# Rope's rotated half by DMAs that exchange even and odd partitions, and four probs buffers, in a fused sink-attention, routed-expert and window-attention kernel

### What is the reference?

```python
H, KV, DH = (16, 4, 64)
WINDOW = 128
def _apply_rope(x, sin, cos):
    x1, x2 = (x[..., ::2], x[..., 1::2])
    out = jnp.stack([x1 * cos - x2 * sin, x1 * sin + x2 * cos], axis=-1)
    return out.reshape(x.shape)
h = _rmsnorm(x, attn_norm_w)
qkv = h @ qkv_w + qkv_b
...
q = _apply_rope(q, sin, cos)
k = _apply_rope(k, sin, cos)
...
logits = jnp.einsum('bhqd,bhkd->bhqk', q, k) / math.sqrt(DH)
mask = (j > i) | (i - j > WINDOW)
logits = jnp.where(mask, -jnp.inf, logits)
lse = jax.nn.logsumexp(logits, axis=-1, keepdims=True)
denom_log = jnp.logaddexp(lse, attn_sink.reshape(1, H, 1, 1))
attn = jnp.exp(logits - denom_log)
y = jnp.einsum('bhqk,bhkd->bhqd', attn, v)
x = x + (y @ proj_w + proj_b)
...
```

### Which lines change?

In six points. (1) The rotated weights, their ten products per batch and their bias go. ScalarE copies each product with its bias out of PSUM into one of three row buffers, SyncE issues two DMAs that write its odd partitions to the even ones of `rope_b` and the reverse, and VectorE multiplies `rope_b` by a sin table that carries the sign, two chunks behind the multiply by cos. (2) `probs` has four buffers (two of them also hold rope rows), and the maxima run two pairs ahead. (3) The rope slots are six and run on over batches. (4) The four banks take four chunks in turn. (5) The late weight loads are issued by ScalarE at the start of the phase, and the experts' loads by SyncE after the last exchange of the first batch. (6) The last take-out and the projection of the third block of a batch, with its addition, move past the end of the pairs.

```diff
--- before
+++ after
@@ -40,7 +40,7 @@
 KDUP = 4
-ROPES = 5
+ROPES = 6
 LIN_ONE = 1.0001
@@ -205,28 +205,19 @@
                                     sink[:, 8 * up + 4 * half:8 * up + 4 * half + 4])
-            link(dve.tensor_scalar(qkb[0:QCH, 0, :], qkb[0:QCH, 0, :], DH ** -0.5, None, ALU.mult))
-            s = qkb[:, 0, :].rearrange("c (e t) -> c e t", t=2)
-            d = qkb[:, 1, :].rearrange("c (e t) -> c e t", t=2)
-            dve.tensor_scalar(d[:, :, 0], s[:, :, 1], -1.0, None, ALU.mult)
-            dve.tensor_copy(d[:, :, 1], s[:, :, 0]).then_inc(ready, 1)
-            s = g.w_qk[:, :, :].rearrange("p c (e t) -> p c e t", t=2)
-            d = g.w_rot[:, :, :].rearrange("p c (e t) -> p c e t", t=2)
-            dve.tensor_scalar(d[:, :, :, 0], s[:, :, :, 1], -1.0, None, ALU.mult)
-            dve.tensor_copy(d[:, :, :, 1], s[:, :, :, 0])
+            link(dve.tensor_scalar(qkb[0:QCH, :], qkb[0:QCH, :], DH ** -0.5, None, ALU.mult))
+            dve.sem_inc(ready, 1)
             link(dve.tensor_scalar(g.neg_sink[:, :], g.row[:, a:b], -1.0, None, ALU.mult))
             dve.wait_ge(spread, 1)
-            dve.tensor_copy(g.qk_bias[:, :], banks[0][:, 0:2 * NCH]).then_inc(kept, 1)
+            dve.tensor_copy(g.qk_bias[:, :], banks[0][:, 0:NCH]).then_inc(kept, 1)
             pe.wait_ge(ready, 1)
-            for v in range(2):
-                last_turn = pe.transpose(banks[0][:, v * NCH:(v + 1) * NCH], qkb[:, v, :], ident[0:NCH, 0:NCH])
-            last_turn.then_inc(spread, 1)
+            pe.transpose(banks[0][:, 0:NCH], qkb[:, :], ident[0:NCH, 0:NCH]).then_inc(spread, 1)
@@ -270,14 +261,17 @@
-    def load_rest(sp):
+    def load_late(act):
         for dst, src in late:
-            sp.dma_start(dst, src).then_inc(loaded_late, 16)
+            act.dma_start(dst, src).then_inc(loaded_late, 16)
+    def load_last(sp):
         for dst, src in last:
-    return load_rest, later
+    return (load_late, load_last), later
@@ -358,7 +352,7 @@
         rope_b = sb("rope_b", [P, ROPES, SEQ])
-        probs = sb("probs", [P, 2, 2, 2 * P])
+        probs = sb("probs", [P, 4, 2, 2 * P])
@@ -378,13 +372,18 @@
+        QK = 3
+        qk_rows = (hn[:, :, :].rearrange("p i d -> p (i d)"), probs[:, 2].rearrange("p h k -> p (h k)"),
+                   probs[:, 3].rearrange("p h k -> p (h k)"))
         KCH = NCH - QCH
         normed, hT_turned, hT_ready = S(tag + "_normed"), S(tag + "_hT_turned"), S(tag + "_hT")
-        qk_made, roped_parts, lowered = S(tag + "_qk"), S(tag + "_rope_parts"), S(tag + "_lowered")
+        qk_made, lowered = S(tag + "_qk"), S(tag + "_lowered")
+        qk_out, cos_made, sin_made = S(tag + "_qk_out"), S(tag + "_cos_made"), S(tag + "_sin_made")
+        swapped = [S(f"{tag}_swapped{i}") for i in range(QK)]
         rope_summed, rope_rounded = S(tag + "_rope_summed"), S(tag + "_rope_rounded")
@@ -394,7 +393,14 @@
         centred, u_made = S(tag + "_centred"), S(tag + "_u_made")
-        qk_banks = (scores[0:2], scores[2:4])
+        def qk_bank(k):
+            return scores[(k + 2) % 4]
+        def swaps(n):
+            return 32 * (n // QK + 1)
         v_banks = turned
@@ -448,12 +454,21 @@
                 def add_parts(b, k):
-                    dve.wait_ge(roped_parts, b * NCH + k + 1)
+                    dve.wait_ge(sin_made, b * NCH + k + 1)
                     if k - 1 not in VECTOR_SUMS and k:
                         dve.wait_ge(rope_summed, b * NCH + k)
-                    at = rope_a[:, k % ROPES, :]
-                    dve.tensor_tensor(at, at, rope_b[:, k % ROPES, :], ALU.add).then_inc(rope_summed, 1)
+                    slot = (b * NCH + k) % ROPES
+                    at = rope_a[:, slot, :]
+                    dve.tensor_tensor(at, at, rope_b[:, slot, :], ALU.add).then_inc(rope_summed, 1)
+                def by_sin(b, k):
+                    n = b * NCH + k
+                    dve.wait_ge(swapped[n % QK], swaps(n))
+                    at = rope_b[:, n % ROPES, :]
+                    dve.tensor_tensor(at, at, c.sin, ALU.mult).then_inc(sin_made, 1)
+                    if k in VECTOR_SUMS:
+                        add_parts(b, k)
@@ -467,23 +482,24 @@
-                    add_parts(b, NCH - 1)
+                    by_sin(b, NCH - 2)
+                    by_sin(b, NCH - 1)
                     if tail is not None:
                     for k, ch in enumerate(ORDER):
-                        dve.wait_ge(qk_made, b * NCH + k + 1)
-                        if k >= ROPES:
-                            dve.wait_ge(lowered, b * NCH + k - ROPES + 1)
-                        ba, bb = qk_banks[k % 2]
-                        dve.scalar_tensor_tensor(rope_a[:, k % ROPES, :], ba[:, :], g.qk_bias[:, ch:ch + 1], c.cos,
-                                                 ALU.add, ALU.mult)
-                        dve.scalar_tensor_tensor(rope_b[:, k % ROPES, :], bb[:, :], g.qk_bias[:, NCH + ch:NCH + ch + 1], c.sin,
-                                                 ALU.add, ALU.mult).then_inc(roped_parts, 1)
-                        if k in VECTOR_SUMS and k < NCH - 1:
-                            add_parts(b, k)
+                        n = b * NCH + k
+                        dve.wait_ge(qk_out, n + 1)
+                        if n >= ROPES:
+                            dve.wait_ge(lowered, n - ROPES + 1)
+                        dve.scalar_tensor_tensor(rope_a[:, n % ROPES, :], qk_bank(k)[:, :], g.qk_bias[:, ch:ch + 1], c.cos,
+                                                 ALU.add, ALU.mult).then_inc(cos_made, 1)
+                        if k >= 2:
+                            by_sin(b, k - 2)
+                        if k == 1 and tail is not None:
+                            add_proj(tail, EARLY - 1)
                         if k in VALUES_ADDED:
@@ -509,13 +525,13 @@
                         dve.wait_ge(scored, b * NM + n // 2 + 1)
-                        if n >= 2:
-                            dve.wait_ge(p_turned, b * NP + n - 1)
+                        if n >= 4:
+                            dve.wait_ge(p_turned, b * NP + n - 3)
                         w = keys(blk)
                             col = 4 * k + half + 2 * h
-                            last = dve.tensor_tensor_reduce(out=probs[:, n % 2, h, 0:w], in0=scores[n % 4][:, h * w:(h + 1) * w], in1=mask,
+                            last = dve.tensor_tensor_reduce(out=probs[:, n % 4, h, 0:w], in0=scores[n % 4][:, h * w:(h + 1) * w], in1=mask,
                                                             scale=-1.0, scalar=3.0e38, op0=ALU.add, op1=ALU.min,
@@ -550,18 +566,19 @@
                     row_max(0)
+                    row_max(1)
                     for n in range(NP + 2):
-                        if n + 1 < NP:
-                            row_max(n + 1)
+                        if n == 0:
+                            rope_rest(b, b - 1 if b else None)
+                        if n + 2 < NP:
+                            row_max(n + 2)
                         if 0 <= n - 1 < NP and not by_scalar(n - 1):
                             copy_probs(n - 1)
-                        if n == 0:
-                            rope_rest(b, b - 1 if b else None)
                         if n % PAIRS == PAIRS - 1:
                             scales(n // PAIRS - 1)
-                        if n > 2 * PAIRS and n % PAIRS == 1 and n // PAIRS - 2 < EARLY:
+                        if n > 2 * PAIRS and n % PAIRS == 1 and n // PAIRS - 2 < EARLY - 1:
                             add_proj(b, n // PAIRS - 2)
@@ -576,14 +593,21 @@
                 pairs(NB - 1, True)
+                add_proj(NB - 1, EARLY - 1)
                 for j in range(2 * EARLY, NH):
             def _(sp):
-                if beside is not None:
-                    beside(sp)
+                for n in range(NB * NCH):
+                    sp.wait_ge(qk_out, n + 1)
+                    if n >= ROPES:
+                        sp.wait_ge(rope_summed, n - ROPES + 1)
+                    for odd in range(2):
+                        sp.dma_start(rope_b[odd::2, n % ROPES, :], qk_rows[n % QK][1 - odd::2, :]).then_inc(swapped[n % QK], 16)
+                    if n == NCH - 1 and beside is not None:
+                        beside[1](sp)
@@ -591,15 +615,16 @@
                     high, part = (k_high[:, k, :], k_low[:, k, :]) if k < KCH else (q_high[:, k - KCH, :], q_low[:, k - KCH, :])
-                    pool.tensor_tensor(part, rope_a[:, k % ROPES, :], high, ALU.subtract).then_inc(lowered, 1)
+                    pool.tensor_tensor(part, rope_a[:, (b * NCH + k) % ROPES, :], high, ALU.subtract).then_inc(lowered, 1)
-                            pool.wait_ge(roped_parts, b * NCH + k + 1)
-                            at = rope_a[:, k % ROPES, :]
-                            pool.tensor_tensor(at, at, rope_b[:, k % ROPES, :], ALU.add).then_inc(rope_summed, 1)
+                            pool.wait_ge(sin_made, b * NCH + k + 1)
```

(81 more changed lines are left out.)

### What did one profiled run look like?

How to read it: one execution, slowest core, us unless ns; L and a number is a source line. 1 busy time by engine, 2 the same in 40 slices (tenths; PEclk the granted TensorE clock), 3 DMA queues, 4 the chain that set the end, 5 groups by cost and what they waited for, 6 DMA issues and landing times. The chain is left out here.

```text
span 1682.3 us, 31009 instructions
## 1 busy us (share of the span) xinstructions
PE 1199.6 (71%) x9041; PEld 818.8 (49%) x9044; DVE 1082.1 (64%) x3914; ACT 791.4 (47%) x2297; POOL 662.0 (39%) x746
## 2 busy tenths in 40 slices
PE   3798989892578707878787775798989873788500
PEld 1475757572366503646464543465656552466300
DVE  4777777766645436777768645777777767555322
ACT  1555656552445305757576631655555652444200
POOL 0714141400277556464744002522232300577475
PEclk9798999995599957989898987898989995799855
DMA  3500000000033810010100000000000000244622
GB/s 105 191 2 1 2 1 2 1 2 25 21 98 99 76 33 22 17 26 15 26 14 14 1 0 1 1 2 2 2 1 2 2 5 22 54 99 97 58 53 65
DMA packets 59900, 52.91 MB, mean 31 GB/s; under 512 B 13426, under 2 KB 51956, under 8 KB 59764
## 3 DMA queue, kind: packets, MB, share of 16 engines
q0 software_dynamic: 10240, 20.99, 7.9%
q1 hardware_dynamic: 47588, 29.16, 5.9%
q10 hardware_dynamic: 1936, 1.07, 0.2%
HBM read 33.36 MB, written 15.73 MB: 29 GB/s over the span
## 5 line engine op out<-in xcount | busy, mean ns | idle before, releaser
L649 ACT ACTIVATE f_probs<-f_probs,f_neg_max 128x256 f32<-128x256 f32 (+1 forms) x512 | 241.2, 472 | 103.3 <-DVE f_neg_max L518 101.2
L518 DVE CUSTOM_DVE_ANT_0 f_probs<-bank,const_bf 128x256 f32<-128x256 f32 (+1 forms) x512 | 176.1, 386 | 78.6 <-PE bank L793 78.1
L1133 POOL DMA_INDIRECT f_tile_rows<-rows,f_tile_tokens x192 | 183.5, 956 | 51.6 <-issue 50.5
L793 PE MATMUL bank<-const,f_probs 128*128 128x128 f32 x896 | 160.3, 298 | 59.9 <-ACT f_probs L649 58.6
L613 POOL COPY f_spread<-f_scale 128x1024 f32<-128x1024 f32 x32 | 33.3, 1040 | 396.9 <-DVE f_scale L550 396.9
L793 PEld LDWEIGHTS bank<-const,f_probs 128*128 128x128 f32 x896 | 100.5, 147 | 103.4 <-ACT f_probs L649 90.1
L1217 DVE COPY f_tile_actT<-bank 128x128 f32<-128x128 f32 x192 | 55.9, 291 | 137.4 <-PE bank L1181 136.1
L1176 PE MATMUL bank<-w_up,f_tile_rowsT 128*128 x384 | 135.3, 436 | 0.1
L528 DVE COPY f_probs_T<-bank 128x512 f32<-128x512 f32 (+1 forms) x192 | 119.2, 621 | 20.2 <-PE bank L812 17.0
L812 PE MATMUL bank<-f_probs_T,f_v 128*64 128x128 f32 x1792 | 128.5, 285 | 0.0
L1201 ACT ACTIVATE f_tile_rowsT<-bank,col 128x128 f32<-128x128 f32 x192 | 70.5, 367 | 121.5 <-PE bank L1169 118.0
(11 more groups left out here) (285 smaller groups left out, 3006.7 us busy)
## 6 DMA issues: line engine op xcount, KB each, us to landing
expert_rows<-f_tile_y SPq DMA_DIRECT2D x192, 64.0 KB
w_up<-in_L_ffn_W_up SPq DMA_DIRECT2D x2, 2048.0 KB, 11.7
f_tile_rows<-rows,f_tile_tokens POOLq DMA_INDIRECT x192, 2.8
rows<-f_rms_rows SPq DMA_DIRECT2D x8, 256.0 KB, 2.5
l_own_a<-l_dup SPq DMA_DIRECT2D x16, 128.0 KB, 2.4
l_fetched_rows<-expert_rows,l_slots POOLq DMA_INDIRECT x64, 2.5
f_c_rows<-expert_rows,route_slot POOLq DMA_INDIRECT x64, 2.5
out_dram<-x SPq DMA_DIRECT2D x1, 1024.0 KB, 5.1
```

Source lines behind the costliest of these rows:

```text
L518: last = dve.tensor_tensor_reduce(out=probs[:, n % 2, h, 0:w], in0=scores[n % 4][:, h * w:(h + 1) * w], in1=mask, scale=-1.0, scalar=3.0e3 ...
L649: last = act.activation(probs[:, n % 2, h, 0:w], probs[:, n % 2, h, 0:w], ACT.Exp, scale=-1.0, bias=neg[:, blk, col:col + 1], accum_out=su ...
L793: last = pe.transpose(turned[n % 2][:, at:at + P], probs[:, n % 2, h, j * P:(j + 1) * P], ident)
L1133: pool.indirect_dma_start(out=rows[:, j, :], out_offset=None, in_=g.rows_dram, in_offset=bass.IndirectOffsetOnAxis(ap=idx[:, j:j + 1], axi ...
```

### How long did it take before?

| what | value |
|---|---|
| time, median of 3 | 1680.63 us (1680.13 to 1686.27) |
| profiled execution | 1684.06 us |
| its span in the profile | 1682.3 us |
| mean granted TensorE clock | 0.853 |
| TensorE matmul busy | 1199.6 us, 71% |
| VectorE busy | 1082.1 us, 64% |
| ScalarE busy | 791.4 us, 47% |
| GpSimd busy | 662.0 us, 39% |

### What did the forecast say?

The prediction took GpSimd and VectorE to pace the rope stages and TensorE to be nearly full in the pairs apart from its waits for exponentials. Terms +28 - 30 + 13 = +11 us gave about 1690 us, range 1652 to 1722.

### Did it help?

Run time went up by 1.6%.

The changed kernel takes 1709.38 us (1707.76 to 1710.07, median of 4) against 1680.38 us (1678.96 to 1686.27, also of 4) of the kernel before: a ratio of 1.0164, 95% interval 1.0139 to 1.0190, or 29 us slower. The profiled execution took 1707.76 us (span 1705.9), that of before 1684.06 (span 1682.3), so the two traces differ by 23.6 us; the other 5 us are the distance of these two executions from their medians.

What follows compares the result with a forecast made beforehand.

Steps and rivals of the forecast that it cites:

- The opening: Before batch 0: late loads issued by ScalarE ahead of its scaling of hT, +14 us, less 1 us for unmade rotated weights.
- The pairs: 32 head pairs per batch: four probs buffers and earlier maxima halve TensorE's 59.9 us wait for the exponentials, -30 us.
- The rope stages: Ten rope chunks opening each of eight batches, paced by GpSimd and VectorE: +3.5 us a batch, +28 us.
- the exclusion: Rope stage: VectorE's SBUF-only multiply by sin takes 1.67 us beside GpSimd, 0.69 alone; ten add about 7 us, half perhaps hidden.
- The DMA itself: Rope stage: the exchange lands in about 3 us, three row buffers carry one chunk per 1.5 us; it doesn't bind.
- The strongest case for a faster kernel: VectorE and GpSimd hardly disturb each other, rope stages hold or shorten, pairs give back 40 us: 1650 us; faster 0.36.

### Why was the prediction wrong in size?

The forecast was slower, by 11 us, to 1691 (given as 1690); measured was 29 us slower, 1709.4. The side, given 0.50, and the wide range (1652 to 1722) held, the size did not. It was a sum of three terms.

- **The opening, forecast +13 us.** The late weight loads moved to ScalarE ahead of its scaling of hT, which every rope product of the first batch reads. hT came at 43.7 us instead of 29.6, as forecast, the first multiply by cos 13.2 us later, and nothing recovered it: with those loads issued by SyncE behind the first batch's exchanges, the kernel took 1694.5 us, 14.9 less. This step was right, within the spread of that kernel's times (1688.8 to 1698.1).
- **The pairs, forecast -30 us** from four probs buffers and maxima two pairs ahead. With two buffers and one pair ahead in the changed kernel, it took 1734.8 us, 25.4 more, and its eight batches were 31.6 us longer in the trace. Mechanism and size held. TensorE's wait for the exponentials fell by only 15 us from the kernel before (59.9 to 44.5). Against the changed kernel with two buffers (66.2) it fell by 22, and with the rope stages mended it was 26.6, so a part of this wait goes with the rope stages and not with the buffers.
- **The rope stages, forecast +28 us. This is the step that failed.** The eight batches together became 8.3 us longer in the trace although the pairs gave back 31.6, so the rope stages lost about 40 us, 5 a batch, and by the timed runs 47 (20.3 + 26.9). The forecast saw one cause, the exclusion of VectorE's and GpSimd's operations between SBUF tiles, and gave it 3.5 us a batch. It exists: with the multiply by sin reading PSUM, its mean fell from 964 to 740 ns, GpSimd's q subtraction from 1475 to 1260 ns, and the time by 20.3 us, of which 15 lie in the batches (1.9 each). So that term was somewhat over-sized. The larger cause was not in the sum at all: the order.
- **The order.** The exchange needs time to land, so the multiply by sin runs two chunks behind the multiply by cos. Before, VectorE finished the first chunk while it waited for the second chunk's product. Now that wait, 3.73 us, is idle. The multiplies by sin and the sums of the first two chunks, and the next chunks' multiplies by cos, heap up behind it, and GpSimd's first sum starts 12.4 us into the stage instead of 7.1. GpSimd paces the stage and ends 7 us later, and the next scores wait 72.9 us in the whole kernel, nearly all for it (11.9 before, and not for GpSimd). With the multiply by sin out of PSUM and directly behind the multiply by cos, and ScalarE's rounding one chunk behind instead of three, the kernel took 1662.1 us, 26.9 less than with the lag. GpSimd's first sum then started after 8.8 us instead of 12.1. In one and the same batch its last subtraction ended 34.2 us into the stage in the changed kernel, 32.5 with the multiply by sin out of PSUM, 27.8 with the lag gone too, and 27.2 before. Of the rest of the late start, 1.0 us is the projection that moved to the stage's start: with it back in the pairs, GpSimd's first subtraction came that much earlier. The DMA itself, landing in 2.0 us, was forecast not to bind, and didn't: without it, and with everything else in its order, GpSimd's first subtraction came 8.35 us into the stage, as with it (8.36). The error was to read a hidden transfer as a free one. Its price is the lag that hides it, at the start of every stage.

The main cause of the 29 us is thus that the rope stages lost about 47 us, by the lag (26.9 as timed) and by the exclusion (20.3); the opening lost 14.9 more, and the pairs gave back 25.4. These add to 36.7 and not 29. Most of the gap is in how they were timed: the changed kernel was not timed beside these kernels, and the kernel before was 2 us faster beside them. With each kernel set against the kernel before beside it, the four are 26.6, 18.2, 12.8 and 27.5 us and add to 30.1; each is uncertain by some 5 us. The sum of the two rope losses is firmer than their split, since out of PSUM with the lag a bank is held two chunks longer, and TensorE's rope products waited 18.3 us for that, against 2.3 in the changed kernel and 5.5 without the lag; this makes the exclusion look smaller and the lag larger. A few us remain open: the stretch behind the last batch varied by 3 us (309.0 to 312.1) among kernels whose code is the same there, by the profile of one execution each. So does what TensorE's granted clock did: it fell from 0.94 to 0.88 in the batches, was 0.90 in the kernel without the lag, and no run moves it alone.

The exclusion agrees with the Trainium skill's page "SBUF — State Buffer", section "Who interferes with whom": a VectorE instruction with two inputs in SBUF contends with a GpSimd instruction that reads SBUF. Here the multiply by cos, with one input in PSUM, kept its 746 ns in both kernels, while the sum by VectorE, with both in SBUF, went from a mean of 840 ns to 1325. The sums before and after:

```profile
L456 DVE TENSOR_TENSOR f_rope_a<-f_rope_a,f_rope_b 128x512 f32<-128x512 f32 x32 | 26.9, 840 | 2.6 <-POOL f_rope_a L602 1.9
```

```profile
L463 DVE TENSOR_TENSOR f_rope_a<-f_rope_a,f_rope_b 128x512 f32<-128x512 f32 x32 | 42.4, 1325 | 10.6 <-POOL f_rope_a L627 9.8
```

The strongest case for a faster kernel, that the two engines hardly disturb each other and the pairs give 40 us, failed on both counts.

### What carries over to other kernels?

When a detour (a DMA, another engine) is hidden by running its consumer some steps behind, price the lag at the start and end of each stage, not only the landing time: ask what the in-order engine did with the first step's slot before, and what stands ahead of it in its program now. When work leaves TensorE, look at who paces the stage; here 80 products went away, TensorE was 62 us less busy, and the stages got longer, since GpSimd set the pace, started later, and was slowed by its partner's new operands. Loads that an engine issues ahead of its first piece of the critical chain can cost their issue time in full: here ScalarE's first step came 14 us later, and 12.8 to 14.9 us of it reached the end.

### What did the runs show of the hardware?

- The slowdown goes both ways: VectorE's SBUF-only sum and multiply took 1.40 to 1.52 us beside GpSimd instead of 0.68 to 0.69, and GpSimd's subtraction 1.60 us instead of 1.16, while VectorE's multiplies out of PSUM were untouched (0.74 to 0.75 us).
- An exchange of even and odd partitions by two DMAs of 128 KB between SBUF tiles landed in 2.0 us each (median), and three row buffers kept up with a stage that takes a chunk every 2.8 us: ScalarE's copies waited 0.9 us for them in the whole kernel.
- Removing DMAs can cost time: a row buffer read by a DMA was free earlier than one read by VectorE two chunks behind (1725.3 us without the exchange, 1709.4 with it).
